# Four projections in a row from batch 16 on, and h taken from PSUM in halves

**Profiler page.** The page is one execution under the profiler, slowest core; times in us unless marked ns, Lnnn a source line. Parts: engine busy times, 40 slices in busy tenths (PEclk is TensorE's granted clock), DMA queues, the critical chain, the costliest instruction groups (busy, mean ns, idle before and its releaser), DMA issues.

```text
span 1184.8 us, 20961 instructions
## 1 busy us (share of the span) xinstructions
PE 1176.8 (99%) x6246; PEld 1006.8 (85%) x6247; DVE 943.0 (80%) x929; ACT 884.8 (75%) x1794; POOL 614.0 (52%) x1180
## 2 busy tenths in 40 slices
PE   8999999999999999999999999999999999999998
PEld 6888888888888888888888888888888888888887
DVE  6888778887888788778878887888788778877887
ACT  7777777777777777777777777777777777777773
POOL 2365555555455555555554555555545545554554
PEclk9999999999999999999999999999999999999999
DMA  7453433344443444433444434433333333333311
GB/s 267 131 174 107 145 121 112 118 149 135 124 128 132 129 124 133 151 110 120 141 142 124 124 127 139 124 106 134 114 106 114 133 107 106 121 127 106 107 71 72
DMA packets 43510, 149.77 MB, mean 126 GB/s; under 512 B 5722, under 2 KB 7131, under 8 KB 43484
## 3 DMA queue, kind: packets, MB, share of 16 engines
q1 hardware_dynamic: 40136, 141.12, 34.5%
q0 software_dynamic: 2304, 8.39, 4.5%
q10 hardware_dynamic: 1044, 0.01, 0.1%
HBM read 74.00 MB, written 75.50 MB: 126 GB/s over the span
## 4 chain that ended last, share of the span: by engine, by line
PE 98%; ACT 1%; DVE 0%; issue 0%; POOL 0%; DMA 0%; DVEq 0%; POOLq 0%
PE big_ps L405 77%; PE h_ps L364 19%; PE big_ps L417 0%; PE big_ps L444 0%; DVE h L509 0%; ACT xc L286 0%; ACT hw L309 0%; ACT x_copy L278 0%; POOL hw L741 0%; DVE signT L550 0%; PE idle_ps L417 0%; ACT w_sign L319 0%; DMA ys<-in_fside_8xS 0%; PE big_ps L431 0%; ACT hi L294 0%
## 5 line engine op out<-in xcount | busy, mean ns | idle before, releaser
L405 PE MATMUL big_ps<-signT,hi 128*128 128x512 f32 x2032 | 639.8, 395 | 1.3 <-DVE signT L550 0.8
L405 PE MATMUL big_ps<-signT,lo 128*128 128x512 f32 x2032 | 628.8, 390 | 0.0
L309 ACT ACTIVATE hw<-h,lnw_t 128x128 f32<-128x128 f32 x1016 | 311.7, 389 | 267.1 <-DVE h L509 267.1
L769 POOL TENSOR_TENSOR rstd_side<-var_side,neg_half 32x4 f32<-32x4 f32 x128 | 275.3, 2151 | 399.7 <-DVE var_side L545 399.7
L405 PEld LDWEIGHTS big_ps<-signT,lo 128*128 128x128 f32 x2032 | 381.5, 188 | 81.2
L405 PEld LDWEIGHTS big_ps<-signT,hi 128*128 128x128 f32 x2032 | 372.4, 188 | 73.5 <-issue 1.8
L509 DVE TENSOR_TENSOR h<-h_ps,bias_dev 128x1024 f32<-128x1024 f32 x128 | 156.7, 1224 | 224.2 <-PE h_ps L364 224.2
L364 PEld LDWEIGHTS h_ps<-subj_w,xc 128*128 128x128 f32 x2048 | 249.7, 193 | 11.8 <-issue 2.3
L364 PE MATMUL h_ps<-subj_w,xc 128*128 x2048 | 251.1, 276 | 1.0 <-ACT xc L286 1.0
L775 POOL COPY rstd<-rstd_side 32x1 f32<-32x1 f32 x512 | 198.9, 388 | 23.8
L759 POOL COPY sq_side<-sq_turn 32x32 f32<-32x32 f32 x512 | 120.9, 236 | 128.9 <-DVE sq_turn L535 113.2
(11 more groups left out here) (61 smaller groups left out, 336.8 us busy)
## 6 DMA issues: line engine op xcount, KB each, us to landing
out<-ys SPq DMA_DIRECT2D x127, 512.0 KB, 2.9
first_xs<-in_x SPq DMA_DIRECT2D x64, 512.0 KB, 4.0
w_rows<-in_x SPq DMA_DIRECT2D x64, 512.0 KB, 4.0
out<-out_shift POOLq DMA_DIRECT2D x16, 512.0 KB, 5.3
w_rows<-in_L_ffn_weight SPq DMA_DIRECT2D x8, 512.0 KB, 9.5
subj_w<-in_L_cond_weights SPq DMA_DIRECT2D x1, 512.0 KB, 4.9
out_gain<-in_L_ffn_gamma SPq DMA_DIRECT2D x1, 512.0 KB, 13.1
w_rows<-in_L_ffn_ln_bias SPq DMA_DIRECT2D x1, 512.0 KB, 6.7
```

Source lines behind the costliest of these rows:

```text
L309: last = nc.scalar.activation(hw[:, par, k * P:(k + 1) * P], h[:, par, k * P:(k + 1) * P], ACT.Copy, scale=lnw_t[:, k:k + 1])
L405: return nc.tensor.matmul(big_ps[:, par, o:o + HALF], part[:, par, k * P:(k + 1) * P], signT[:, k, o:o + HALF], start=(k == 0 and part is hi),
L769: nc.gpsimd.tensor_tensor(rstd_side[:], var_side[:], neg_half[0:Q, :].broadcast_to([Q, NQ]), ALU.pow).then_inc(rstd_side_done, 1)
```

**Old kernel.**

- time, median of 3 (lowest to highest): 1186.66 us (1186.63 to 1189.01)
- profiled execution: time, span: 1186.67 us, 1184.8 us
- busy: PE, PE weight loads, DVE, ACT, POOL: 99%, 85%, 80%, 75%, 52%
- chain that ended last: PE 98% (large product L405 77%, projection L364 19%), ACT 1%
- granted TensorE clock, mean: 1.0 of full speed
- DMA over the span: 126 GB/s

**Computes.**

```python
B, C, T = 128, 128, 1024            # x is (128, 128, 1024) f32; subjects index 8 matrices of 128x128
h   = einsum('bct,bcd->bdt', x, w[subjects]) + b[subjects][:, :, None]
m   = mean(h, axis=-1);  var = mean(square(h - m), axis=-1)
xn  = (h - m) * rsqrt(var + 1e-5) * ln_weight + ln_bias
out = x + einsum('bsk,ok->bso', xn, sign(weight)) * max(abs(weight)) * gamma + beta   # weight: 1024x1024
```

**Modification.** Batches 0 to 15 keep the alternating order. From batch 16 on TensorE works in groups of four: projections of batches n+1 to n+4 one after the other, then the large products of n to n+3. For that `xc` and `h` get four slots each (two of each lie in the space of `w_sign`, no longer needed by then), and the projections alternate between two PSUM homes, `h_ps` and the space of the former idle and spare tiles. A projection of the groups signals after its first four matmuls and after its last; VectorE takes h in two instructions of 512 columns (`group_take`), and a projection waits for the halves of the projection two before it. In VectorE's program the variance of the waiting batch stands behind the first h of a group; elsewhere it follows the shift of x. ScalarE runs up to four batches ahead with the centring and, in windows 12 to 14, centres two batches each. The core of the diff:

```diff
         def _(act):
...
+            def group(n, u, loads, size, more):
+
+                def ahead(j):
+                    centre(n + GROUP + j, u + GROUP + j, loads + (u + GROUP + j) // UNROLL, True, j % GROUP)
+
+                weigh(n + 1, 1, 1, True)
+                high_part(n + 1, 1, True)
+                square(n + 1, 1)
+                weigh(n + 2, 0, 2, True)
+                if more > 0:
+                    ahead(1)
+                square(n + 2, 2)
+                high_part(n + 2, 0, True)
+                weigh(n + 3, 1, 3, True)
...
+            with act.Fori(LATE // UNROLL, B // UNROLL - 1) as g:
+                for u in (0, GROUP):
+                    group(UNROLL * g + u, u, g + 1, GROUP, GROUP)
...
         def _(pe):
...
+            def group_project(b, slot, to, waits=True):
 
                 s = pe.value_load(subj_id[0:1, bass.ds(b, 1)], min_val=0, max_val=S - 1)
                 pe.wait_ge(centred, b + 1)
+                if waits:
+                    pe.wait_ge(h_half_done, b - (LATE + 2))
+                for k in range(K):
+                    if k == K // 2:
+                        pe.wait_ge(h_done, b - 1)
+                    last = nc.tensor.matmul(h_pss[to][:, k * P:(k + 1) * P], xcs[slot][:, k * P:(k + 1) * P],
+                                            subj_w[:, bass.ds(s, 1), :].rearrange("c a d -> c (a d)"),
+                                            start=True, stop=True)
+                    if k == K // 2 - 1:
+                        last.then_inc(projected_half, 1)
+                last.then_inc(projected, 1)
...
+            def group(n, halves_behind=GROUP):
+
+                for j in range(1, GROUP + 1):
+                    if j == 2 and halves_behind < GROUP:
+                        pe.wait_ge(h_done, LATE + 1)
+                    group_project(n + j, j % GROUP, j % 2, j > GROUP - halves_behind)
+                for j in range(GROUP):
+                    large_product(n + j, j % 2, True)
+
+            group(LATE, GROUP - 2)
+            with pe.Fori(LATE // GROUP + 1, B // GROUP - 1) as g:
+                group(GROUP * g)
...
         def _(dve):
...
+            def group_take(b, slot, home):
+
+                s = dve.value_load(subj_id[0:1, bass.ds(b, 1)], min_val=0, max_val=S - 1)
+                dve.wait_ge(squared, b - (GROUP - 1))
+                dve.wait_ge(hw_done, b - (GROUP - 1))
+                for n, (ready, count, made) in enumerate(((projected_half, b - LATE, h_half_done),
+                                                          (projected, b + 1, h_done))):
+                    cols = slice(n * HALF, (n + 1) * HALF)
+                    dve.wait_ge(ready, count)
+                    nc.vector.tensor_tensor(hs[slot][:, cols].rearrange("p (k d) -> p k d", d=P),
+                                            h_pss[home][:, cols].rearrange("p (k d) -> p k d", d=P),
+                                            bias_dev[:, bass.ds(s, 1), :].broadcast_to([P, K // 2, C]),
+                                            ALU.add).then_inc(made, 1)
...
+            def group_window(m, u, stores, taken, late, ahead):
+
+                scale_product(m, u)
+                for j in range(1, taken + 1):
+                    group_take(m + 1 + j, (u + 1 + j) % GROUP, (u + 1 + j) % 2)
+                    if j == 1:
+                        variance(m + 1)
+                add_x(m, u, stores, late)
+                if ahead:
+                    low_part(m + 2, u % 2, True)
+                    sum_partitions(m + 2)
+                    shift_x(m + 2, u + 2)
+                    if u % GROUP != GROUP - 2:
+                        variance(m + 2)
+
             with dve.Fori(LATE // UNROLL, B // UNROLL - 1) as g:
-                for u in range(1, UNROLL + 1):
-                    window(UNROLL * g + u, u, (UNROLL // 2) * g + (u - 1) // 2, True, shift_x)
...
+                for u in range(-1, UNROLL - 1):
+                    group_window(UNROLL * g + u, u, (UNROLL // 2) * g + u // 2,
+                                 GROUP if u % GROUP == GROUP - 1 else 0, True, True)
```

More of the change, by code:

```diff
@@ L46 @@
 UNROLL = 8
-PE_UNROLL = 4
+GROUP = 4
+SPREAD = 14
 FIRST_SLOTS = 4
@@ L113, in adaln_ffn, with in_signs, slot_of @@
         bias_row = ys[0:1, 0, :]
+        def in_signs(n):
+            return w_sign[:, 2 * n:2 * n + 2, :].rearrange("p k o -> p (k o)").bitcast(f32)
+        xcs = (xc[:, 0, :], xc[:, 1, :], in_signs(0), in_signs(1))
+        hs = (h[:, 0, :], h[:, 1, :], in_signs(2), in_signs(3))
+        def slot_of(b):
+            return b % 2 if b < SPREAD else b % GROUP
         def xs(u):
@@ L126, in adaln_ffn @@
         idle_in = sb("idle_in", [P, HALF], bf16)
-        idle_ps = ps("idle_ps", [P, HALF])
-        spare_ps = ps("spare_ps", [P, HALF])
+        other_ps = ps("other_ps", [P, T])
+        idle_ps = other_ps[:, 0:HALF]
+        spare_ps = other_ps[:, HALF:T]
+        h_pss = (h_ps[:], other_ps[:])
         def last_ps(o, width):
@@ L134, in adaln_ffn @@
         turn_ps = [tile.bitcast(bf16).rearrange("p (k o) -> p k o", k=K)
-                   for tile in (big_ps[:, 1, 0:HALF], big_ps[:, 1, HALF:T], big_ps[:, 0, HALF:T], spare_ps[:])]
+                   for tile in (big_ps[:, 1, 0:HALF], big_ps[:, 1, HALF:T], big_ps[:, 0, HALF:T], spare_ps)]
         x_loaded = [sem(f"x_loaded{n}") for n in range(UNROLL)]
@@ L172, in adaln_ffn @@
         projected = sem("projected")
+        projected_half = sem("projected_half")
+        h_half_done = sem("h_half_done")
         h_done = sem("h_done")
@@ L272, in _, with centre @@
                .then_inc(lnw_loaded, 16)
-            def centre(b, u, loads, steady):
+            def centre(b, u, loads, steady, slot=None):
                 par = u % 2
@@ L283, in centre @@
                 act.wait_ge(mean_done, b + 1)
-                if steady:
+                if slot is not None:
+                    act.wait_ge(projected, b - (GROUP - 1))
+                elif steady:
                     act.wait_ge(projected, b - 1)
-                nc.scalar.activation(xc[:, par, :], xs(u), ACT.Identity,
+                nc.scalar.activation(xcs[par if slot is None else slot], xs(u), ACT.Identity,
                                      bias=x_mean_neg[:, par:par + 1]).then_inc(centred, 1)
@@ L294, in high_part, with square, weigh @@
                 nc.scalar.activation(hi[:, par, :], hw[:, par, :], ACT.Copy).then_inc(hi_done, 1)
-            def square(b, par, first=False):
+            def square(b, slot, first=False):
                 if not first:
                     act.wait_ge(sq_turned, b)
-                nc.scalar.activation(sq[:], h[:, par, :], ACT.Square, scale=1.0 / math.sqrt(T))\
+                nc.scalar.activation(sq[:], hs[slot], ACT.Square, scale=1.0 / math.sqrt(T))\
                   .then_inc(squared, 1)
-            def scale_and_square(b, par, steady, squares=True):
+            def weigh(b, par, slot, steady):
                 act.wait_ge(h_done, b + 1)
@@ L309, in scale_and_square @@
                     last = nc.scalar.activation(hw[:, par, k * P:(k + 1) * P],
-                                                h[:, par, k * P:(k + 1) * P],
+                                                hs[slot][:, k * P:(k + 1) * P],
                                                 ACT.Copy, scale=lnw_t[:, k:k + 1])
                 last.then_inc(hw_done, 1)
+            def scale_and_square(b, par, steady, slot=None, squares=True):
+                slot = par if slot is None else slot
+                weigh(b, par, slot, steady)
                 high_part(b, par, steady)
                 if squares:
-                    square(b, par)
+                    square(b, slot)
             def sign(j):
@@ L341, in _ @@
             square(2, 0)
-            for i in range(2, UNROLL):
+            for i in range(2, SPREAD - 2):
                 window(i, i, 1, True)
[L344 to L352, removed]
+            act.wait_ge(lnb_step, K)
@@ new lines, in _ @@
+            for i in range(SPREAD - 2, LATE - 1):
+                ahead = 2 * i - (SPREAD - 4)
+                centre(ahead, ahead, ahead // UNROLL + 1, True, slot_of(ahead))
+                scale_and_square(i + 1, (i + 1) % 2, True, slot_of(i + 1))
+                centre(ahead + 1, ahead + 1, (ahead + 1) // UNROLL + 1, True, slot_of(ahead + 1))
+            scale_and_square(LATE, 0, True, 0)
+            centre(LATE + GROUP, LATE + GROUP, (LATE + GROUP) // UNROLL + 1, True, 0)
+            def group(n, u, loads, size, more):
[10 more added lines that the diff above has]
+                weigh(n + 3, 1, 3, True)
+                if more > 1:
+                    ahead(2)
+                square(n + 3, 3)
+                high_part(n + 3, 1, True)
+                if size == GROUP:
+                    weigh(n + 4, 0, 0, True)
+                if more > 2:
+                    ahead(3)
+                if size == GROUP:
+                    square(n + 4, 0)
```

(67 more changed lines are left out.)

**Outcome.** Change in run time: +0.21%.

| | before | after |
|---|---|---|
| time, median | 1186.74 us (22 runs, 1186.19 to 1189.36) | 1189.57 us (22 runs, 1188.64 to 1191.3) |
| ratio after to before, 95% interval | | 1.0021 (1.0016 to 1.0027) |
| span of the profiled execution | 1184.8 us | 1187.3 us |
| busy: PE, PEld, DVE, ACT, POOL | 99%, 85%, 80%, 75%, 52% | 99%, 85%, 81%, 74%, 50% |

What follows compares the result with a forecast made beforehand. TensorE was taken to bound the kernel, at 98% of the chain that ended last. From 1186.7 us, 10 us of saved changes of kind went off and 0.5 us came on, giving about 1177.3 us, range 1174.5 to 1184 us.

Steps and rivals of the forecast that it cites:

- 0.12 us for a large product that follows a projection: TensorE's large products: one following a projection pays about 0.12 us; 28 x 3 x 0.12 = 10 us go.
- 1.70 us, for a whole projection: TensorE: a projection takes 1.70 us from start to start; in a group projections follow each other every 1.7 us.
- TensorE bounds the kernel: TensorE is 98% of the chain that ended last and hardly idles; other engines count only if they make it wait.
- VectorE keeps up with the burst: VectorE takes one h in 1.22 us, halves add perhaps 0.1 us; the third projection has about 1 us in hand.
- The forecast's strongest way to a slower kernel: VectorE takes late after scaling, TensorE stops each burst: 0.8 us a group, 22 us, about 1199 us; slower 0.08.
- The hand-over at batch 16 and the double centrings: Hand-over and double centrings of windows 12 to 14: may cost up to 1 us, once.
- the size of the saving: Batches 16 to 127, 28 groups: three of four large products no longer follow a projection, 10 us go.
- I expect few new waits: TensorE's bursts: VectorE's takes and the work behind them keep up, ScalarE and VectorE have idle time; 0.5 us added.

**Why the forecast of a gain failed.**

The forecast was 1177.3 us, 9.4 us less than before; the kernel takes 1189.57 us, 2.8 us more.

**The main cause of the loss: a register load of TensorE in the burst meets the opening of an adding DMA.** TensorE fetches the subject's number by a register load ahead of every projection. In an undisturbed burst such a load takes 0.30 us. Ahead of the third projection it took 1.5 us in 15 of the 28 bursts, each time where it began 0.35 us after the first packet of a DMA that GpSimd issues (it adds the shift into one of the first 16 batches). TensorE's sequencer issues nothing meanwhile. In the burst little but the 1.79 us of one projection covers the load and the 0.6 us of register work behind it. In the burst at 604.54 us the load begins at 606.22 us and the third projection was due at 608.11 us (1.79 us after the second), so a load of up to about 1.3 us is covered (an estimate from these times). One of 1.07 us, in the group of batch 20, left no gap; one of 1.48 us let TensorE run dry. That costs 0.36 us a group, 15 x 0.36 = 5.4 us. With nothing changed but these DMAs, issued two batches later, the kernel took 1184.07 us against 1186.64 us of before, and every group 36.19 us. With VectorE's loads taken out of the burst the loss stayed (1189.88 us). With TensorE's own taken out the gap inside the burst went, but four loads in a row made a new gap ahead of nearly every burst, and that kernel took 1192.98 us.

The kernel before does not pay, moved DMAs or not (1186.64 us both). Its load runs about 4 us ahead of its projection, beside a large product (the last at 1160.7 us for a projection at 1164.80 us), and it falls 2.1 to 2.3 us behind the adding DMA's first packet, where it took 0.30 us in 16 of 16. So it has much cover and does not meet the opening either. An estimate from these numbers is that 1.5 us of load and 0.6 us of register work would fit into the 4 us; no run shows it.

**What was forecast to be gained was mis-sized.** The forecast took 0.12 us for a large product that follows a projection, by the distance of starts (7.37 us in place of 7.25 us), and so 28 x 3 x 0.12 = 10 us. It took the other distance, 1.70 us, for a whole projection. But the row of a projection shows 16 passes in 1.95 us, and a single pass lasts 0.275 us by itself, so the passes advance by (1.95 - 0.275)/15 = 0.112 us, and sixteen are 1.79 us. The first record of the large product starts 0.25 us before the projection's last record ends, where two neighbours of one kind overlap by 0.16 us. This 0.09 us of overlap was booked as a saving waiting to be had. When projections follow each other it comes back three times a group, 1.79 us in place of 1.70 us. The kernel with each projection doubled measured 1.783 us each. What is left is 9.073 - 1.787 - 32 x 0.2267 = 0.03 us a window, and a group of the changed kernel saves 0.09 us of its 36.28 us. So 2.5 us were to be had, not 10, and with the DMAs moved 2.6 us (1186.64 - 1184.07) were.

That the 0.03 us are the price of a change of kind is not shown. With a second change there and back in each window a steady window grew by 0.007 us only. The extra time stands in the first five pairs of a large product (0.55 and four times about 0.46 us, in place of 0.45 us), and what slows them is open.

**What held.** TensorE bounds the kernel before and after. VectorE keeps up with the burst: where no register load is long, no projection waits for a take, even with the variance and the scaling between. The forecast's strongest way to a slower kernel (8 in 100 for any loss), VectorE taking h too late and stopping TensorE in each burst, named the wrong engine: VectorE's second take was 1 us late in the same bursts, but with that removed the time did not fall. The hand-over at batch 16 and the double centrings left no gap of TensorE: the projection of batch 16 starts at 157.48 us and the first burst at 166.56 us, 9.08 us later.

**The steps that failed** are two. The larger is the size of the saving: 0.12 us for a large product behind a projection, 10 us in all, where 0.03 us and 2.5 us were measured. The other is "I expect few new waits", priced at 0.5 us in all, where TensorE lost 5.4 us to its own long loads. It compared engines only by their busy rows and left out what sequencers do, which parts 1 and 5 of the page do not count. The load itself stands in the trace of the kernel before, as a row of TensorE's sequencer. Together the two make 7.5 + 4.9 = 12.4 us; the forecast was off by 12.3 us. (The forecast's sum, 1186.7 - 10 + 0.5, is 1177.2 us and not 1177.3 us, which changes nothing.)

The Trainium skill, page "DMA: Bandwidth & Descriptors", section "Latency and other measured facts", gives a floor of about 600 ns for a `tensor_load`. The trace of the changed kernel has 297 ns as minimum and 309 ns as median of TensorE's loads, so the measurement decides: the plain load is half of that, and 1.5 us at the opening of the adding DMA. The same section offers, as a guess, that descriptor rings kept in SBUF for DMAs issued by GpSimd make some SBUF ports busier; no run here shows whether that holds the load up.

**What to carry to other kernels.**

When short work is put back to back, list what the sequencer does between two pieces (register loads, checks, branches) and ask how much queued work covers it, also when it takes five times its usual length. To price a change of kind between pipelined matmuls, take the pace from single passes, or from a row's length less one pass, never from the distance between the starts of two merged rows. When a reorder gains less than hoped, look for something periodic that its new phase now meets; moving that by two steps may be the whole repair, as it was here.

**What the runs showed of the hardware.**

- A register load from SBUF took 0.30 us in the median of the changed kernel, on TensorE and VectorE alike. Within a microsecond of the first packet of a DMA of 512 KB that GpSimd issued and that adds into HBM it took 1.5 us on TensorE, 15 times of 15, where it began 0.35 us after that packet. On VectorE, 0.7 to 0.85 us after the packet, it took 1.1 to 1.2 us, 16 times of 16. In the burst of batch 20 TensorE's began 0.2 us after the packet and took 1.07 us, and no gap came of it. Both loads at 606 us ended about 2 us after the first packet (605.9 us, ended 607.7 and 607.9 us). Loads that began 2.1 us and more after it took 0.30 to 0.31 us with the DMA still moving (16 of 16 in the kernel before). Whether the queue, the adding or the address in SBUF matters was not tried.
- Shorter delays came without an adding DMA and stayed unexplained: 0.54 to 0.56 us for the first load of most groups on TensorE, 0.55 us in the median for VectorE's loads of the kernel before. Both stayed without consequence.
- TensorE's sequencer ran about 4 us ahead during large products of 128x512 matmuls. Four register loads in a row, 3.7 us with the work between them, still emptied the queue, for 0.53 us.
- A 128x128 f32 matmul of 128 columns is two records that follow each other every 0.112 us; eight of them cost 1.783 us.
